# Attention's row on five engines: another order of the reciprocals' way back, the scores, the lower halves and the statistics

**Profile.** One profiled execution on the slowest core, in us unless ns is written; L12 is line 12 of the kernel. 1 busy time (PEld: TensorE's weight loads), 2 busy tenths in 40 slices (PEclk: granted clock), 3 DMA queues, 4 the chain that ended last, 5 costly groups with the idle time before them and its releaser, 6 DMA issues. The chain is left out here.

```text
span 4581.5 us, 121246 instructions
## 1 busy us (share of the span) xinstructions
PE 4118.9 (90%) x35360; PEld 3364.4 (73%) x35360; DVE 3190.7 (70%) x10981; ACT 3183.2 (69%) x6214; POOL 1877.6 (41%) x3120
## 2 busy tenths in 40 slices
PE   6999999999999999997999869999769995899997
PEld 5777777777777777774778658999657785799986
DVE  4666666666666666664999708889979994389888
ACT  4666666666666666664999726777769994477776
POOL 4333333333333333332444304545544441155555
PEclk9999999999999999998999989999989997999999
DMA  4555555555555555554588698999337777999973
GB/s 113 145 144 144 144 144 144 144 144 144 143 144 143 144 144 144 143 144 126 148 230 233 200 348 308 319 319 329 125 111 221 221 239 233 351 334 315 318 244 115
DMA packets 728658, 910.16 MB, mean 199 GB/s; under 512 B 49056, under 2 KB 413088, under 8 KB 724384
## 3 DMA queue, kind: packets, MB, share of 16 engines
q1 hardware_dynamic: 728480, 908.26, 66.3%
HBM read 471.87 MB, written 234.88 MB: 154 GB/s over the span
## 5 line engine op out<-in xcount | busy, mean ns | idle before, releaser
L251 DVE TENSOR_REDUCE at_row_max<-at_bank_s 128x2 f32<-128x512 f32 x1024 | 702.2, 686 | 292.6 <-PE at_bank_s L368 292.4
L317 ACT ACTIVATE at_pT<-at_bank_sT 128x512 f32<-128x512 f32 x1024 | 581.9, 597 | 41.7 <-PE at_bank_sT L380 35.3
L380 PE MATMUL at_bank_sT<-at_packed 128*128 128x256 f32 x2048 | 521.0, 336 | 0.7 <-ACT at_pT L317 0.5
L225 POOL TENSOR_TENSOR at_var_eps<-at_mean_var,at_eps 128x2 f32<-128x2 f32 x256 | 49.9, 195 | 1084.2 <-DVE at_mean_var L298 1084.2
L324 ACT ACTIVATE at_parts<-at_bank_kq 128x1024 fp32r<-128x1024 f32 x256 | 262.2, 1024 | 302.0 <-PE at_bank_kq L404 302.0
L368 PE MATMUL at_bank_s<-at_packed 96*128 96x256 f32 x2048 | 424.4, 306 | 10.7 <-issue 2.8
L292 DVE RECIPROCAL at_recip<-at_bank_o 128x8 f32<-128x8 f32 x256 | 53.1, 208 | 519.7 <-PE at_bank_o L453 519.7
L219 POOL TENSOR_SCALAR at_xn<-at_x_in,at_mean_var,at_rstd 128x128 f32<-128x128 f32 x512 | 402.3, 794 | 0.5
L380 PEld LDWEIGHTS at_bank_sT<-at_packed 128*128 128x128 f32 x2048 | 328.4, 190 | 43.8 <-issue 2.0
L337 ACT ACTIVATE at_heads<-at_bank_o 128x512 f32<-128x512 f32 x256 | 152.8, 597 | 280.2 <-PE at_bank_o L388 280.2
L368 PEld LDWEIGHTS at_bank_s<-at_packed 96*128 96x128 f32 x2048 | 313.3, 190 | 42.2 <-issue 22.5
(11 more groups left out here) (206 smaller groups left out, 11552.9 us busy)
## 6 DMA issues: line engine op xcount, KB each, us to landing
at_packed<-at_parts SPq DMA_DIRECT2D x1024, 192.0 KB, 3.3
ab<-po_ab_out SPq DMA_DIRECT2D x16, 4096.0 KB, 23.3
to_a_in<-ab SPq DMA_DIRECT2D x128, 512.0 KB, 4.9
to_b_in<-ab SPq DMA_DIRECT2D x128, 512.0 KB, 6.6
ab<-pi_ab_out SPq DMA_DIRECT2D x16, 4096.0 KB, 23.9
ti_a_in<-ab SPq DMA_DIRECT2D x128, 512.0 KB, 4.8
ti_b_in<-ab SPq DMA_DIRECT2D x128, 512.0 KB, 6.5
at_x_in<-in_x SPq DMA_DIRECT2D x256, 128.0 KB, 2.9
```

The costliest lines, as they stand in the source:

```text
L251: nc.vector.tensor_reduce(row_max[s.buf(0)][:, :, h], bank_s[h % 2][:].rearrange("p (t k) -> p t k", t=QT), AX_X, ALU.max).then_inc(row_ma ...
L317: nc.scalar.activation(pT[s.buf(-1)][pair][:, t, :, :].rearrange("p h q -> p (h q)"), bank_sT[t][:], ACT.Exp, scale=SCALE).then_inc(p_set, 1)
L380: last = nc.tensor.matmul(bank_sT[t][:, i * T:(i + 1) * T], packed[b][:, h, KEYS, t * P:(t + 1) * P], packed[b][:, h, QUERIES, :], start=T ...
```

**Timings so far.**

- device time, median of 3: 4579.92 us (4579.19 to 4581.34)
- the profiled execution's own time: 4583.35 us
- its span: 4581.5 us
- granted TensorE clock, mean of the span: 0.975
- busy, share of the span: PE, PEld, DVE, ACT, POOL: 90%, 73%, 70%, 69%, 41%
- stretch 1000 to 1800 us (all attention): PE, DVE, ACT, POOL busy: 758.40, 482.61, 536.94, 311.25 us
- granted clock in that stretch: 1.00
- DMA share and rate in that stretch: 0.57, 144 GB/s

**Task.**

```python
# z is (1, 256, 256, 128); 4 heads of 32
mu = mean(z, -1); var = mean(square(z - mu), -1)
zn = (z - mu) * rsqrt(var + 1e-5) * ln_g + ln_b
q, k, v = split(zn @ w_qkv + b_qkv)
attn = softmax(einsum('brqhd,brkhd->brhqk', q, k) / sqrt(32))
out = einsum('brhqk,brkhd->brqhd', attn, v)
z = z + (out @ w_proj + b_proj)
# then: two triangle multiplications of z (outgoing, incoming), each with layer norms and gates
```

**Patch.** VectorE: the maximum of the second scores goes ahead of the multiplication by the reciprocals, that of the third ahead of the low part, and that of the fourth ahead of statistics and residual, which change places; the aggregation of the statistics goes ahead of the reciprocal. ScalarE: the first exponentials go ahead of the high part, and the copy of v ahead of the negated maxima. TensorE: scores and transposed scores alternate, the way back of the reciprocals goes behind the second transposed scores, the projection behind the transposes of xn, the product for v ahead of the turn of the maxima. No operation is added or removed.

```diff
--- before.py
+++ after.py
@@ -252,11 +252,12 @@
                                                     AX_X, ALU.max).then_inc(row_max_set, 1)
 
                     maximum(0)
+                    maximum(1)
                     if s.has(-3):
                         dve.wait_ge(recip_turned, s.row(-2))
                         wait(dve, proj_done, s.row(-3))
                         nc.vector.tensor_tensor(attT[:], bank_o[:, SUM], heads[:, OUT], ALU.mult).then_inc(att_set, 1)
-                    maximum(1)
+                    maximum(2)
                     if s.has(2):
                         b = s.buf(2)
                         dve.wait_ge(hi_split, s.row(3))
@@ -264,7 +265,13 @@
                             dve.wait_ge(packed_moved[s.buf(0, 4)], (s.turn(0, 4) + 1) * (16 * PACK_DMAS))
                         nc.vector.tensor_tensor(parts[b][:, K_LO:Q_LO - 1:Q_LO - K_LO, :], bank_kq[:].rearrange("p (a t) -> p a t", a=2),
                                                 parts[b][:, K_HI:Q_HI + 1:Q_HI - K_HI, :].bitcast(F32), ALU.subtract).then_inc(lo_split, 1)
-                    maximum(2)
+                    maximum(3)
+                    if s.has(4):
+                        b = s.buf(4)
+                        dve.wait_ge(x_loaded[b], (s.turn(4) + 1) * 16)
+                        for t in range(QT):
+                            last = nc.vector.bn_stats(stats[b][:, t, :], x_in[b][:, t, :])
+                        last.then_inc(stats_set, 1)
                     if s.has(-3):
                         b = s.buf(-3)
                         dve.wait_ge(proj_done, s.row(-2))
@@ -272,13 +279,6 @@
                         wait(dve, y_stored[b], s.turn(-3) * 16)
                         nc.vector.tensor_tensor(y[b][:], bank_v[:, QT * D:2 * QT * D].rearrange("p (t c) -> p t c", t=QT), x_bias[b][:],
                                                 ALU.add).then_inc(y_set, 1)
-                    if s.has(4):
-                        b = s.buf(4)
-                        dve.wait_ge(x_loaded[b], (s.turn(4) + 1) * 16)
-                        for t in range(QT):
-                            last = nc.vector.bn_stats(stats[b][:, t, :], x_in[b][:, t, :])
-                        last.then_inc(stats_set, 1)
-                    maximum(3)
                     if s.has(0):
                         b = s.buf(0)
                         if s.has(4):
@@ -287,9 +287,6 @@
                         nc.vector.tensor_copy(max_hl[b][:, :, 0:2 * H:2], row_max[b][:]).then_inc(max_hi_set, 1)
                         dve.wait_ge(max_hi_set, s.row(1))
                         nc.vector.tensor_tensor(max_hl[b][:, :, 1:2 * H:2], row_max[b][:], max_hl[b][:, :, 0:2 * H:2], ALU.subtract).then_inc(max_split, 1)
-                    if s.has(-2):
-                        dve.wait_ge(sums_turned, s.row(-1))
-                        nc.vector.reciprocal(recip[:], bank_o[:, SUM].rearrange("p (t h d) -> p t h d", t=QT, h=H)[:, :, :, 0]).then_inc(recip_set, 1)
                     if s.has(4):
                         b = s.buf(4)
                         if not s.has(0):
@@ -297,6 +294,9 @@
                         for t in range(QT):
                             last = nc.vector.bn_aggr(mean_var[b][:, t, :], stats[b][:, t, :])
                         last.then_inc(mean_set, 1)
+                    if s.has(-2):
+                        dve.wait_ge(sums_turned, s.row(-1))
+                        nc.vector.reciprocal(recip[:], bank_o[:, SUM].rearrange("p (t h d) -> p t h d", t=QT, h=H)[:, :, :, 0]).then_inc(recip_set, 1)
 
                 all_slots(dve, slot)
 
@@ -317,13 +317,13 @@
                             nc.scalar.activation(pT[s.buf(-1)][pair][:, t, :, :].rearrange("p h q -> p (h q)"), bank_sT[t][:], ACT.Exp,
                                                  scale=SCALE).then_inc(p_set, 1)
 
+                    exps(0)
                     if s.has(2):
                         act.wait_ge(kq_done, s.row(3))
                         if s.has(0):
                             act.wait_ge(packed_moved[s.buf(0, 4)], (s.turn(0, 4) + 1) * (16 * PACK_DMAS))
                         nc.scalar.activation(parts[s.buf(2)][:].rearrange("p (a n) t -> p a n t", a=2)[:, :, 0:BLOCKS:2, :],
                                              bank_kq[:].rearrange("p (a n t) -> p a n t", a=2, n=1).to_broadcast([P, 2, 2, T]), ACT.Identity).then_inc(hi_split, 1)
-                    exps(0)
                     exps(1)
                     exps(2)
                     if s.has(3):
@@ -335,16 +335,16 @@
                         act.wait_ge(pv_done, s.row(-1))
                         wait(act, att_set, s.row(-2))
                         nc.scalar.activation(heads[:], bank_o[:], ACT.Identity).then_inc(heads_copied, 1)
+                    if s.has(2):
+                        act.wait_ge(v_done, s.row(3))
+                        wait(act, pv_done, s.row(-1))
+                        nc.scalar.activation(v[s.buf(2, 4)][:], bank_v[:, 0:QT * D].rearrange("p (t h d) -> p t h d", t=QT, h=H),
+                                             ACT.Identity).then_inc(v_copied, 1)
                     if s.has(0):
                         act.wait_ge(maxT_done, s.row(1))
                         nc.scalar.activation(packed[s.buf(0, 4)][MAX_ROWS, :, QUERIES, :],
                                              bank_T[MAX_ROWS, T:2 * T].rearrange("p (a t) -> p a t", a=1).to_broadcast([HD, H, T]), ACT.Copy,
                                              scale=-1.0).then_inc(neg_max_set, 1)
-                    if s.has(2):
-                        act.wait_ge(v_done, s.row(3))
-                        wait(act, pv_done, s.row(-1))
-                        nc.scalar.activation(v[s.buf(2, 4)][:], bank_v[:, 0:QT * D].rearrange("p (t h d) -> p t h d", t=QT, h=H),
-                                             ACT.Identity).then_inc(v_copied, 1)
 
                 all_slots(act, slot)
 
@@ -390,13 +390,6 @@
                         return last
 
                     scores(0)
-                    if s.has(-3):
-                        pe.wait_ge(recip_set, s.row(-2))
-                        for t in range(QT):
-                            for h in range(H):
-                                last = nc.tensor.matmul(bank_o[HD * h:HD * (h + 1), T + t * P:T + (t + 1) * P], recip[:, t, h:h + 1].to_broadcast([P, HD]),
-                                                        ident[:], start=True, stop=True)
-                        last.then_inc(recip_turned, 1)
                     if s.has(2):
                         pe.wait_ge(zT_copied, s.row(3))
                         wait(pe, lo_split, s.row(2))
@@ -405,6 +398,24 @@
                         last.then_inc(kq_done, 1)
                     scoresT(0)
                     scores(1)
+                    scoresT(1)
+                    if s.has(-3):
+                        pe.wait_ge(recip_set, s.row(-2))
+                        for t in range(QT):
+                            for h in range(H):
+                                last = nc.tensor.matmul(bank_o[HD * h:HD * (h + 1), T + t * P:T + (t + 1) * P], recip[:, t, h:h + 1].to_broadcast([P, HD]),
+                                                        ident[:], start=True, stop=True)
+                        last.then_inc(recip_turned, 1)
+                    scores(2)
+                    scoresT(2)
+                    scores(3)
+                    if s.has(3):
+                        pe.wait_ge(xn_set, s.row(4))
+                        if s.has(-1):
+                            pe.wait_ge(neg_max_set, s.row(0))
+                        for t in range(QT):
+                            last = nc.tensor.transpose(bank_T[:, t * P:(t + 1) * P], xn[s.buf(3)][:, t, :], ident[:])
+                        last.then_inc(zT_done, 1)
                     if s.has(-3):
                         pe.wait_ge(att_set, s.row(-2))
                         if s.has(1):
@@ -414,23 +425,20 @@
                         for t in range(QT):
                             last = nc.tensor.matmul(bank_v[:, (QT + t) * D:(QT + t + 1) * D], attT[:, t * P:(t + 1) * P], wp[:], start=True, stop=True)
                         last.then_inc(proj_done, 1)
-                    scoresT(1)
-                    scores(2)
-                    scores(3)
-                    scoresT(2)
-                    if s.has(3):
-                        pe.wait_ge(xn_set, s.row(4))
-                        if s.has(-1):
-                            pe.wait_ge(neg_max_set, s.row(0))
-                        for t in range(QT):
-                            last = nc.tensor.transpose(bank_T[:, t * P:(t + 1) * P], xn[s.buf(3)][:, t, :], ident[:])
-                        last.then_inc(zT_done, 1)
                     scoresT(3)
                     if s.has(-2):
                         pe.wait_ge(p_set, s.row(-1) * UNITS)
                         wait(pe, att_set, s.row(-2))
```

(16 more changed lines are left out.)

**Outcome.** Run time went up by 6.0%.

The changed kernel takes 4856.84 us (median of 4, 4853.3 to 4862.19) against 4580.63 us of the kernel before in the same comparison (median of 4): ratio 1.0602, interval 1.0584 to 1.0621.

A forecast was written before the change was run, and what follows sets the result against it. A two-row loop through the x_res load was taken to bound the attention layer: 7.0 + 0.1 + 0.7 + 0.7 + 8.6 = 17.1 us, 8.55 a row against 8.12, times 256 rows 110 us more: 4685 us, range 4600 to 4725.

The forecast's parts named there:

- Slower, because the low part stands behind the third maximum: Attention layer: lo_split behind the third maximum and the reciprocals' multiplication lengthens the two-row loop; 110 us more, chance of slower 0.82.
- The loop's length: Attention layer, lo_split through packs, x_res, x_bias, xn and PE back to lo_split: 17.1 us for two rows, 8.55 a row.
- The starting point: Attention loop before the change: 10.45 us to the wait's end plus 5.7 us of PE work, 16.15 us for two rows.
- the path through PE, from the transposes of xn to the third scores: Attention layer, TensorE: the third scores are reached about 7.0 us after the transposes of xn.
- The way back of the reciprocals no longer waits for VectorE: Attention layer, TensorE: the wait for DVE before the way back of the reciprocals is removed, about 0.2 us a row.
- Statistics aggregated ahead of the reciprocal gain nothing while x_res comes later: Attention layer, VectorE: statistics no longer sit behind the reciprocal, but gain nothing where x_res is the later of the two.
- The later negated maxima just meet PE: Attention layer: the negated maxima come 0.4 us later and just meet PE.
- The strongest way to the other side: Attention layer: PE's queue, not the loop, paces rows; removed waits give 7.8 us a row, about 4500 us; chance of faster 0.13.

**Why the prediction had the direction and the mechanism, and missed the time.**

The main cause, stated outright: the low part of keys and queries is finished later, and the load of x_res, which GpSimd needs before it normalises xn, is queued behind the packs of that low part. The loop this closes over two rows became longer than PE's work, so that PE stood still for 2.1 us in every second row, and at most of these waits (all 43 in the stretch from 1000 to 1800 us) it was granted half its clock for about 3.4 us. With GpSimd's normalisation put ahead of the piece that waits for x_res, nothing else undone, the changed kernel took 4388.86 us instead of 4856.84. Of the 276 us, at least about 156 are the clock and at most about 120 the loop: with PE given useless products during the wait, the clock stayed up and the kernel took 4700.52 us.

- **Slower, because the low part stands behind the third maximum: right.** The kernel before with that one move alone took 4705.2 us, 126 us more; the changed kernel with the split of keys and queries moved back ahead, high and low part, took 4542.4 us.
- **The loop's length, forecast at 17.1 us for two rows, 8.55 a row, or 110 us: right in size, for the loop alone.** Where the clock was kept up by added products, the kernel took about 120 us more than before, and where it stayed up in the changed kernel itself two rows took 17.15 us (332.78 to 349.93). From the third maximum's start until the transposes two stages on, the forecast had 0.7 + 0.7 + 8.6 = 10.0 us; the trace has 1014.53 until 1024.49, 9.96. The starting point, 16.15 us for two rows, was the pair that was read; the mean of the 800 us was 16.4 us (97 or 98 rows), 8.2 a row where the forecast took 8.12.
- **The step that failed: the path through PE, from the transposes of xn to the third scores, taken as 7.0 us at full clock.** With the 0.1 us behind it the forecast has 7.1 us from the transposes to the third maximum. The trace has 8.80 us (1005.73 to 1014.53) in the rows with half the clock, and 7.11 us (1014.82 to 1021.93) in the rows between: 1.69 us more, 1.54 of them in the weighted values, which took 3.40 instead of 1.86 us. 8.80 + 9.96 is the 18.76 us measured for two rows. The forecast never asked what the longer wait would do to the clock. The wait itself could be had from the numbers at hand: the loop's 17.1 us less PE's own work of two rows, 15.4 us, is 1.7 us, and 2.1 us with the 0.2 us a row that the forecast took off. What a wait of that length does to the clock the stretch of the kernel before could not show, where the waits were of 0.7 us.
- **The way back of the reciprocals no longer waits for VectorE, about 0.2 us a row: right, and probably harmful here.** A row that doesn't wait for xn fell from the 7.72 us read before to 7.4 us, by the whole new order; the way back's own share was not separated. In a loop that PE doesn't pace, faster PE work becomes longer waiting. With the low part alone moved the wait was 1.53 us and the clock mostly stayed (0.99), with the whole change it was 2.14 us and the mean clock 0.91. That the shorter row is what made this difference is argued; no run changed it alone.
- **Statistics aggregated ahead of the reciprocal gain nothing while x_res comes later: right, as far as the trace shows.** x_bias waited for x_res in all 86 rows of the stretch, 2.6 us on average, after rstd was long ready.
- **The later negated maxima just meet PE: about right.** PE's weight loads wait 0.2 us for them in most rows; with the loop cut the rows still take 7.4 us.
- **The strongest way to the other side, PE pacing the rows at 7.8 us and a time near 4500: did not happen.** It is what the kernel does once x_res no longer stands in front of xn, at 7.4 us a row and 4388.86 us.

The Trainium skill has the clock's part of this: "TensorE: Matmul & The Clock Gate", section "HAM oscillation — how this bites in real kernels", describes a loop in which a wait for a transfer in each round puts PE at half rate for the start of the next, and prices it at the throttled time times 1 - 1.2/2.4. For the 3.4 us at half clock seen here (about 1007.0 to 1010.4) this gives 1.7 us, an estimate by that page; the trace agrees, with 1.69 us. The waits of that section are of 3 to 5 us; here they were of 2.1 us, and the measurement decides.

The same skill's "Perfetto Trace Analysis", section "Optimization Strategy", says to find the gaps of the busiest engine and follow each back to what it waits for, which was the useful reading here. PE's busy share was already 95% of the stretch before (758.40 of 800 us), and of the 41.6 us in between 30.5 were the wait for xn, behind which the loop stood.

**What to carry to other kernels.**

When an engine waits in every second row, look for a loop that spans two rows and write down all of it, queues included; moving an instruction ahead of a link in that loop costs its time even if the engine that runs it has slack. A transfer needed soon should not be queued behind transfers that wait for late results, and an operation that waits for it should not stand in front of one that doesn't. Before lengthening a wait of TensorE, price the clock too: in this kernel waits of 1.5 us were nearly free of it (4 of 46), and those of 2.1 us cost another 1.7 us each between 1000 and 1800 us, but nothing between 250 and 360 us.

**What the runs showed of the hardware that was not expected.**

- Waits of TensorE of 2.1 us, inside otherwise dense work, can cost half the clock: at all 43 of them between 1000 and 1800 us it fell, for about 3.4 us. It did not always fall at the same point: in one case work restarted at 1005.7 us and the clock fell at about 1007.0, at the next wait it fell about 0.4 us before work restarted at 1024.49.
- The wait's length alone doesn't decide. Between 250 and 360 us of the same trace the clock stayed at 1.00 with waits that grew to 2.15 us, while with the low part alone moved, 4 of 46 waits of about 1.5 us brought it down. Waits of 0.7 us left it at 1.00. What else it takes stays open.
- Work that nobody reads made the kernel faster: about 1.9 us of products in every second row took 156 us off.
- ScalarE's high part and VectorE's low part were moved back together in one run; how much each of them gives in the changed kernel was not separated.
